# One vision-transformer layer: three-image score blocks, five-pass split products and a fused second projection

### Which function is being tuned?

```python
h = patches @ W.T + b + pos_embed                     # after the class token: (64, 37, 192)
n = layernorm(h)
q, k, v = n @ w_q, n @ w_k, n @ w_v                   # per head, 8 x 96
h = h + softmax(q @ k.T * 96 ** -0.5 + pos_bias(rel_emb)) @ v @ w_o
x = layernorm(h)
normed = ln(x, g1, b1)
scores = sigmoid(normed @ Wr + br)
_, idx = top_k(-scores, 6)
q, kk, v = normed @ Wq + bq, normed @ Wk + bk, normed @ Wv + bv    # 12 heads x 16
attn_out = softmax(q @ kk.T / 4) @ v @ Wo + bo
w = scores / (sum(scores) + 1e-6)
pooled = einsum('bl,bld->bd', w, normed)
mix_out = (normed + scores[..., None] * pooled[:, None]) @ Wm + bm
y = x + where(attn_mask, attn_out, mix_out)
h = h + y + gelu(ln(y, g2, b2) @ W1 + bf1) @ W2 + bf2
```

### Which lines change?

- All blocks of the first attention are three images wide (QUADS x G = 6 units of four heads and one group): 4 score products of up to 111 columns, a mask that holds images apart, added with the bias, four exponentials with their sums, 4 turned blocks, 4 products with the values. The order is all groups of the first four heads, then of the others. The softmax's multiply is on GpSimd.
- Split products take rows 0 to 127 in three passes and rows 128 to 191 stacked twice (high and rest below each other) in two: five passes of 128 rows. The second block's projections and the first feed-forward layer are split too.
- Queries and keys of the second block are one product of 384 columns per group, made for all tokens; values and mix another. Keys are turned and selected queries gathered after it. The mix is one product with a row-weight matrix. The router is a multiply with a sum on VectorE. The feed-forward works on blocks of 222 and 74 rows.
- Positions are added by a matmul; bias windows are read straight from the sums and repeated by a matmul.

```diff
 def values
-    for p, (x, w) in enumerate(((n1_hi, w_v_hi), (n1_lo, w_v_hi), (n1_hi, w_v_lo))):
-        for k in range(2):
-            mm = pe.matmul(pair[V_PAIR[t]][:, quad, 0:QUAD * D1], x[:, k, 2 * t:2 * t + 2]..., w[:, quad, k], ...)
+    pe.matmul(out, n1_hi[:, 0, cols(g)], w_v_hi[:, q], start=True, stop=False)
+    pe.matmul(out, n1_hi[:, 1, cols(g)], w_v_hl[:, q], start=False, stop=False)
+    pe.matmul(out, n1_lo[:, 0, cols(g)], w_v_hi[:, q], start=False, stop=False)
+    pe.matmul(out, n1_lo[:, 1, cols(g)], w_v_hl[:, q], start=False, stop=False)
+    pe.matmul(out, n1_hi[:, 0, cols(g)], w_v_lo[:, q], start=False, stop=True)
 def scores
-    for hd in range(H1):
-        for j in range(2):
-            mm = pe.matmul(..., qk[:, hd, 0, first:first + m], qk[:, hd, 1, first:first + TOK], ...)
+    for i in range(QUAD):
+        hd = q * QUAD + i
+        mm = pe.matmul(bank(SCORE_BANK[q][g], n, i * n, n), qk[:, hd, 0, cols(g)], qk[:, hd, 1, cols(g)], ...)
 def exponent
-    act.activation(exp1[:, t], shifted[:, t], ACT.Exp)
+    for i in range(QUAD):
+        act.activation(exp1[0:n, u, i * n:(i + 1) * n], logits[0:n, u, i * n:(i + 1) * n], ACT.Exp,
+                       bias=negmax[0:n, u, i:i + 1], accum_out=den1[0:n, u, i:i + 1])
 def softmax_norm       # from VectorE to GpSimd
-    dve.tensor_tensor(tile3(probs[:, t, SLOT:]), tile3(exp1[:, t]), den1_inv[:, t]..., ALU.mult)
+    pool.tensor_tensor(probs[0:n, u % RING, 0:QUAD * n]..., exp1[0:n, u, 0:QUAD * n]..., den1_inv[0:n, u]..., ALU.mult)
+def project_2(out, g, w):       # queries_keys2 and values_mix2, in place of keys2, values2, queries2 and router
+    pe.matmul(out, n2_hi[:, g, 0, 0:n], w_b_hi[:, w], start=True, stop=False)
+    pe.matmul(out, n2_hi[:, g, 0, 0:n], w_b_lo[:, w], start=False, stop=False)
+    pe.matmul(out, n2_hi[:, g, 1, 0:n], w_b_hl[:, w], start=False, stop=False)
+    pe.matmul(out, n2_lo[:, g, 0, 0:n], w_b_hi[:, w], start=False, stop=False)
+    return pe.matmul(out, n2_lo[:, g, 1, 0:n], w_b_hl[:, w], start=False, stop=True)
+def router(g):          # on VectorE
+    dve.scalar_tensor_tensor(out=junk[0:n, g], in0=nn2[0:n, g, 0:E], scalar=1.0, in1=w_r[0:n],
+                             op0=ALU.mult, op1=ALU.mult, accum_out=z[0:n, g:g + 1])
 def mix
-    pe.matmul(..., mix_t[0:EC, g, 0], w_m[0:EC, 0], start=True, stop=False)
-    pe.matmul(..., mix_t[:, g, 1], w_m[:, 1], start=False, stop=True)
+    pe.matmul(bank(MIX_BANK, n, 0, E), spread[:, g, 0:n], vm2[:, g, E:], start=True, stop=True)
 def ff1
-    for k in range(2):
-        mm = pe.matmul(ff1_out(g, m), w_ff1[:, k, m * 128:(m + 1) * 128], n3_t[:, g, k, 0:n], ...)
+    pe.matmul(out, w_f_hi[:, w], n3_hi[:, 0, t], start=True, stop=False)
+    pe.matmul(out, w_f_hi[:, w], n3_lo[:, 0, t], start=False, stop=False)
+    pe.matmul(out, w_f_lo[:, w], n3_hi[:, 0, t], start=False, stop=False)
+    pe.matmul(out, w_f_hl[:, w], n3_hi[:, 1, t], start=False, stop=False)
+    pe.matmul(out, w_f_hl[:, w], n3_lo[:, 1, t], start=False, stop=True)
 ScalarE's order
-            round_w_qk(0, 0)
-            copy_v(0)
...
+            copy_rel()
+            round_w_qk(0)
+            round_w_qk(1)
+            copy_v(1)
 TensorE's order
-            scores(0)
-            scores(1)
-            values(2, 1)
...
+            queries_keys(3)
+            scores(0, 0)
+            queries_keys(4)
+            scores(0, 1)
+            queries_keys(5)
+            scores(0, 2)
+            turn_probs(0, 0)
+            scores(1, 0)
+            probs_values(0, 0)
...
```

More of the change, by code:

```diff
@@ L25 @@
 E = 192
[L26 to L30, removed]
+EH = E // 2
+E0, E1 = 128, 64
+EE = E + E1
+PC = CHANNELS * PATCH * PATCH // 128
+IMAGES = (3, 3, 2)
+G = len(IMAGES)
+ROWS = tuple(n * TOK for n in IMAGES)
+AT = tuple(sum(ROWS[:g]) for g in range(G))
 LIVE = BATCH * TOK
-PC = CHANNELS * PATCH * PATCH // 128
+GT = ROWS[0]
 H1, D1 = 8, 96
 QUAD = 4
+QUADS = H1 // QUAD
 QCH = QUAD * D1 // 128
-QUADS = H1 // QUAD
 CHUNKS = QUADS * QCH
 TAIL = 128 - D1
[L39 to L42, removed]
+QV = QUAD * D1
 H2, D2 = 12, 16
-HC = EC // D2
+HC = EH // D2
 SEL = 6
-GS = GB * SEL
-HS = HC * GS
+SLOTS = tuple(n * SEL for n in IMAGES)
+HS = tuple(HC * n for n in SLOTS)
+GS = SLOTS[0]
 FF = 768
@@ L53 @@
 NEG = -1e30
[L54 to L58, removed]
+RELP, TOKP, WIN = 80, 48, 80
+RELW = TOKP + TOK - 1
+WIDE = 96
+MIXP = GT + 1
 CONST, _at = {}, 0
-for _name, _n in (("ident", 128), ("same", GT), ("lower", GT), ("slot", GS), ("headmask", HC), ("apart2", GT),
-                  ("image", GB)):
+for _name, _n in (("ident", 128), ("flip", GT), ("apart", GT), ("same", GT), ("lower", GT), ("slot", GS), ("headq", HC), ("head", HC)):
     CONST[_name] = (_at, _at + _n)
@@ L89, in vit_block @@
         vecs = sb("vecs", [128, VEC_COLS])
[L90 to L93, removed]
+        bq, bk = vecs[0:EH, 0:2], vecs[0:EH, 2:4]
+        br, b_ff1 = vecs[:, 4:5], vecs[:, 5:]
         br_neg = sb("br_neg", [128, 1])
-        warm = sb("warm", [128, 32])
+        rows = sb("rows", [MIXP, len(ROWNAMES), E])
@@ L100, in vit_block @@
-        pos_tok = sb("pos_tok", [GT, E])
+        exp_pos = sb("exp_pos", [RELP, GT + E])
         rel = sb("rel", [RELP, H1, D1])
[L102 to L108, removed]
+        rel_sums, rel_row = sb("rel_sums", [REL, H1]), sb("rel_row", [H1, RELW])
@@ new lines, in vit_block @@
+        windows = sb("windows", [WIN, H1 * TOK])
+        bias_rep = sb("bias_rep", [GT, H1, TOK])
+        bias = sb("bias", [GT, H1, GT])
+        w_v0, w_v1 = sb("w_v0", [E0, QUADS, QV]), sb("w_v1", [E1, QUADS, QV])
+        w_v_hi, w_v_lo, w_v_hl = (sb(n, [128, QUADS, QV], F32R) for n in ("w_v_hi", "w_v_lo", "w_v_hl"))
+        QKW = 2 * QCH * 128
+        w_qk0, w_qk1 = sb("w_qk0", [E0, QUADS, QKW]), sb("w_qk1", [E1, QUADS, QKW])
+        w_qk_hi, w_qk_lo, w_qk_hl = (sb(n, [128, QUADS, QKW], F32R) for n in ("w_qk_hi", "w_qk_lo", "w_qk_hl"))
@@ L146, in vit_block @@
[L146 to L154, removed]
@@ new lines, in vit_block @@
+        junk = sb("junk", [GT, G, E])
+        z, score_e, score_d, score = (sb(n, [GT, G]) for n in ("z", "score_e", "score_d", "score"))
+        less, tied, mine = (sb(n, [GT, G, GT]) for n in ("less", "tied", "mine"))
+        n_less, n_tied, total, total_e, total_inv, share = (
+            sb(n, [GT, G]) for n in ("n_less", "n_tied", "total", "total_e", "total_inv", "share"))
+        sel, unrouted = sb("sel", [GT, G, WIDE]), sb("unrouted", [GT, G])
+        sel_t = sb("sel_t", [WIDE, G, GT])
@@ new lines, in vit_block, with spent @@
+        spread = sb("spread", [MIXP, G, GT])
+        spent_at = [0]
+        def spent(p, *shape):
+            n = 1
+            for d in shape:
+                n *= d
+            lo = spent_at[0]
+            spent_at[0] += n
+            flat = qk_all[0:p, lo:lo + n]
+            return flat.rearrange("p (g n) -> p g n", g=shape[0])
+        qk2, vm2 = spent(GT, G, 2 * E), sb("vm2", [MIXP, G, 2 * E])
+        k2_t = sb("k2_t", [EH + 3, G, 2, GT])
+        q2 = sb("q2", [EH, G, 2, GS])
+        q2_heads = sb("q2_heads", [EH + 3, G, 2, HS[0]])
@@ L223, in vit_block @@
[L223 to L228, removed]
@@ L602, in _ @@
+            load(0)
+            load(1)
+            load_pos()
+            copy_h(0)
+            round_w_v(0)
+            round_n1(0)
+            round_w_v(1)
+            round_n1(1)
+            copy_h(1)
+            copy_v(0)
+            round_n1(2)
+            copy_h(2)
+            copy_rel()
+            round_w_qk(0)
+            round_w_qk(1)
             copy_v(1)
@@ L882, in _ @@
+            invert_den1(0, 2)
+            copy_pt(0, 1)
+            softmax_max(1, 1)
+            invert_den1(1, 0)
+            negate_br()
+            copy_pt(0, 2)
+            split_w_b()
+            copy_pt(1, 0)
+            invert_den1(1, 1)
+            softmax_max(1, 2)
+            split_w_f()
+            copy_pt(1, 1)
             residual1(0)
-            copy_ctx1(2)
-            copy_pt(3)
-            ln2(0)
+            invert_den1(1, 2)
+            gain2(0)
+            router(0)
@@ L900, in _ @@
+            bias_k2(0)
+            split_n2(1)
+            q2_by_head(0)
+            residual1(2)
+            max_2(0)
+            scored(1)
+            gain2(2)
+            router(2)
+            invert_den2(0)
+            route(1)
+            split_n2(2)
+            copy_vm2(1)
+            share_scores(1)
+            scored(2)
+            bias_k2(1)
+            own_ctx2(0)
+            q2_by_head(1)
             route(2)
-            softmax_2(0)
-            sum_scores(1)
-            q2_by_head(1)
@@ L966, in values @@
[L966 to L986 removed]
+                    if g == 0:
+                        pe.wait_ge(ld_pos, 16)
@@ new lines, in tokens, with turn @@
+                    pe.matmul(out, exp_pos[:, 0:n], exp_pos[:, GT:], start=False, stop=True).then_inc(tok_done, 1)
+            def turn(out, src, ready, g, n):
```

(162 more changed lines are left out.)

1560 lines of the change are left out of this document (773 added, 787 removed).

### Where does the old version spend its time?

How to read it: one execution, slowest core, us unless ns; L and a number is a source line. 1 busy time by engine, 2 the same in 40 slices (tenths; PEclk the granted TensorE clock), 3 DMA queues, 4 the chain that set the end, 5 groups by cost and what they waited for, 6 DMA issues and landing times.

```text
span 104.8 us, 2033 instructions; the slowest of 8 cores (101.9 to 104.8 us)
## 1 busy us (share of the span) xinstructions
PE 93.1 (89%) x762; PEld 82.9 (79%) x762; DVE 50.6 (48%) x144; ACT 38.3 (37%) x109; POOL 39.7 (38%) x80
## 2 busy tenths in 40 slices
PE   6537894696899999999999999999999999999980
PEld 5335693384899998988999999999886668799960
DVE  0000429489334444886574525677867844150100
ACT  0400003753523341621331232485664585526220
POOL 7930024174870000511200807287478872072000
PEclk9999999999669999999999999999999999999999
DMA  1999999578789200000000000000000000001100
GB/s 14 255 209 232 230 223 225 151 225 141 196 186 285 65 0 6 0 0 3 6 0 0 0 6 0 0 3 0 3 0 6 0 0 0 0 6 33 33 0 22
DMA packets 3851, 7.24 MB, mean 69 GB/s; under 512 B 1369, under 2 KB 2401, under 8 KB 3842
## 3 DMA queue, kind: packets, MB, share of 16 engines
q1 hardware_dynamic: 3282, 6.29, 25.1%
q10 hardware_dynamic: 560, 0.83, 3.2%
HBM read 6.89 MB, written 0.34 MB: 69 GB/s over the span
## 4 chain that ended last, share of the span: by engine, by line
PE 69%; DMA 12%; DVE 8%; ACT 3%; issue 2%; SPq 2%; POOL 1%; DVEq 0%
DMA rel<-in_rel 12%; PE pair L1010 12%; PE pair L1074 8%; PE pair L1198 8%; PE pair L1210 6%; PE pair L1058 5%; PE pair L984 4%; PE pair L1023 4%; PE pair L1043 4%; DVE n L672 2%; PE pair L1119 2%; PE pair L1113 1%; PE pair L1144 1%; PE pair L1176 1%; PE pair L1170 1%
## 5 line engine op out<-in xcount | busy, mean ns | idle before, releaser
L954 PE MATMUL pair<-w_tok,x_t 128*111 128x192 f32 x36 | 9.3, 418 | 3.8 <-DMA x_t<-in_x_t 3.8
L954 PEld LDWEIGHTS pair<-w_tok,x_t 128*111 128x111 f32 x36 | 7.6, 231 | 5.4 <-DMA x_t<-in_x_t 4.1
L429 POOL TENSOR_TENSOR logits<-logits,rowmax 101x296 f32<-101x296 f32 x4 | 2.7, 682 | 17.3 <-DVE rowmax L710 17.3
L1074 PE MATMUL pair<-w_o,ctx_t 96*111 96x192 f32 x48 | 9.1, 332 | 0.0
L1198 PE MATMUL pair<-qk,w_ff 96*128 96x111 f32 (+1 forms) x72 | 8.7, 275 | 0.3 <-ACT qk L562 0.3
L1198 PEld LDWEIGHTS pair<-qk,w_ff 96*128 96x128 f32 x72 | 8.5, 192 | 0.5 <-issue 0.5
L700 DVE COPY qk<-pair 32x608 f32<-32x608 f32 x6 | 4.8, 794 | 7.9 <-PE pair L1010 7.9
L1074 PEld LDWEIGHTS pair<-w_o,ctx_t 96*111 96x111 f32 x48 | 7.5, 175 | 0.1
L583 ACT ACTIVATE x_t<-pair,vecs 128x111 f32<-128x111 f32 (+1 forms) x18 | 4.9, 341 | 6.4 <-PE pair L1198 6.4
L501 ACT COPY qk<-pair 96x608 f32<-96x608 f32 x6 | 4.0, 663 | 8.1 <-PE pair L1010 8.1
L1210 PE MATMUL pair<-w_ff,x_t 128*111 128x192 f32 (+1 forms) x36 | 6.8, 333 | 0.0
(11 more groups left out here) (152 smaller groups left out, 215.0 us busy)
## 6 DMA issues: line engine op xcount, KB each, us to landing
w_qk<-in_w_qk SPq DMA_DIRECT2D x2, 576.0 KB, 13.9
w_ff<-in_w_ff SPq DMA_DIRECT2D x2, 576.0 KB, 6.3
w_back<-in_w_back SPq DMA_DIRECT2D x1, 720.0 KB, 7.2
x_t<-in_x_t SPq DMA_DIRECT2D x2, 333.0 KB, 11.3
w_tok<-in_w_tok ACTq DMA_DIRECT2D x2, 288.0 KB, 7.1
w_v<-in_w_v SPq DMA_DIRECT2D x2, 288.0 KB, 12.9
w_o<-in_w_o SPq DMA_DIRECT2D x1, 576.0 KB, 5.0
x_t<-in_x_t SPq DMA_DIRECT2D x2, 166.5 KB, 7.3
```

What stands on the lines that cost most here:

```text
L954: mm = pe.matmul(bank(TOK_BANK[g], GT, 0, E), x_t[:, g, c], w_tok[:, c], start=(c == 0), stop=(c == PC - 1))
L1074: mm = pe.matmul(bank(WO_BANK[g], GT, 0, E), ctx1_t[:, hd, cols_of(g)], w_o[:, hd], start=(hd == 0), stop=(hd == H1 - 1))
```

### How fast was the old version?

| | before |
|---|---|
| median of 3 runs (range) | 105.85 us (105.41 to 107.29) |
| profiled execution, its span | 104.8 us, core 6, the slowest of 8 (101.9 to 104.8) |
| TensorE busy | 93.1 us, 89% |
| VectorE, ScalarE, GpSimd busy | 50.6, 38.3, 39.7 us |
| moved by DMA | 7.24 MB, 3851 packets |
| chain that ended last | PE 69%, DMA 12%, DVE 8%, ACT 3% |

### What did the forecast say?

The prediction took TensorE's chain of matmuls from 26.7 us on as the bound: 105.85 - 7 (TensorE) + 1.5 (later keys) + 1.5 (stalls) - 1 (earlier transfers, fewer end gaps) = about 101 us, 8 in 10 between 96.5 and 106.5.

### Faster or slower?

Run time went up by 4.7%.

The changed kernel took 111.16 us (median of 4 runs, 110.29 to 116.31), the kernel before beside it 106.57 us (median of 4, 105.41 to 107.66). The ratio is 1.047, 95% interval 1.031 to 1.064: slower by about 5 us, and outside the forecast range of 96.5 to 106.5.

A forecast was written before the change was run, and what follows sets the result against it.

The forecast's parts named there:

- Passes taken off TensorE count, as long as what feeds them keeps up.: Whole kernel: TensorE's run of matmuls from 26.7 us on sets the end, so removing passes there shortens the time.
- fewer passes for values, keys and queries and for probabilities times values: First attention on TensorE: values save 3.4 us, keys and queries 1.9, probabilities times values 1.2.
- a later start of the keys: First attention: values stand before keys and w_qk's rounding waits for the turned bias, so keys start some 1.5 us later.
- stalls by the exponentials: First attention: 24 exponentials with sums, 13 us of ScalarE, cost perhaps 1.5 us of stalls.
- Keys and queries: First attention: 60 passes of nearly the same width in place of 72 that took 12.14 us, saving 1.9 us.
- The exponentials: First attention, ScalarE: each costs 0.345 us plus 0.198 for its sum; 24 of them make 13 us.
- Feed-forward: First feed-forward layer, 8.0 us before: 60 passes at 0.11 to 0.17 us each, saving 0 to 1.4 us.
- TensorE's savings there are kept only in part: Second block: VectorE gets about 9 us of small steps per group, nearly the block's whole length, limiting TensorE's gain.
- the whole 7 us off TensorE: Whole kernel: TensorE's savings less its added work, about 7 us, subtracted in full from 105.85 us.
- The rival: Three-image softmax and VectorE's second-block chain set the pace; TensorE idles 10 us more, 109 us; chance of slower 0.16.

### Why was the prediction wrong?

**The main cause of the measured outcome: the second block, which grew from 18.9 to 27.8 us on core 1 (end of the first attention to the first feed-forward matmul; 18.9 to 19.0 and 27.5 to 28.0 us over all eight cores), with TensorE at half clock in its last 16 us and on into the feed-forward.** Counted by the products that belong to it, and not by their place in TensorE's list, it grew by 8.4 us ("by work" below). Two losses were shown by taking them away. A GpSimd subtraction of weights, 1.80 us long, behind a shorter GpSimd step, held VectorE in a one-column step (2.37 us in place of 0.16); with this subtraction moved ahead, where it lengthens another VectorE step by only 0.44 us, and nothing else changed, the kernel went from 1.047 of the old time to 1.013. TensorE's clock fell to 0.50 from 75 to 95 us after a stretch in which it had been busy 2.12 of 5 us; with 36 dummy matmuls in its waits and nothing else changed the clock stayed at 1.00 and four runs took 106.39 to 109.07 us where they had taken 110.29 to 116.31. With the subtraction moved and 20 dummies in place of 36 it took 104.56 us, 0.983 (0.979 to 0.987) of the kernel before. So these two made up about 6 us of 111.2 (6.6 between the medians, 5.8 between the lowest runs), and without them the change is a small gain. The split between the two is not exact, since 20 dummies without the moved step were not run.

Part of the clock's loss may be of the change's own making: the kernel before had three dummy matmuls in its second block (at 74.2 and 81.9 us on its slowest core) and held 1.00 there, and the changed kernel has none. Whether those three would have held it was not run.

Point by point:

- *"Passes taken off TensorE count, as long as what feeds them keeps up."* The condition decided, and it did not hold. The chain was 69% TensorE before and 52% after; VectorE went from 8 to 21%.
- *The first attention: fewer passes for values, keys and queries and for probabilities times values; 1.5 us lost to a later start of the keys and 1.5 to stalls by the exponentials.* Right in direction: it ended 4.0 us earlier on core 1, some 5.5 by work. The keys began at 24.7 us, not after 26.7, so the later start did not come. Keys and queries were forecast to save 1.9 us, priced by a run of 72 passes in 12.14 us; in that run twelve passes (27.1 to 30.2 us) stood at half clock, 0.25 us apart, and the others 0.145. Afterwards they came 0.135 us apart, about 8.1 us for 60, with one wait of 0.9, so the saving was some 3 us: larger than forecast, in part because a slow stretch went unseen. The exponentials took what was forecast (8.8 us and 4.5 for their sums, forecast 13), but the stalls were larger than 1.5: TensorE was idle for 2.44 us until GpSimd's multiply ended the first block's softmax, the clock of the next stretch, 40 to 45 us, was 0.66, and a second collision of a weight subtraction on GpSimd with one on VectorE (2.70 us in place of 1.38) made it wait another 1.17.
- *Feed-forward: 0.11 to 0.17 us a pass, 0 to 1.4 us saved.* At the full clock the passes of 222 and of 74 columns both came 0.11 us apart, the lower end of the forecast: 6.7 us for 60 where the old 72 took 8.1, a saving of about 1.4. (The stage went from 16.3 to 12.6 us, but 2.1 of the 16.3 were products and turns of the second block.) In the kernel as changed 22 of its 60 passes ran at half clock on the slowest core, 0.21 us apart, and the stage took 14.5 us on core 1: the saving was gone.
- *Second block: "TensorE's savings there are kept only in part", by VectorE's small steps.* This is the step that failed. The forecast still expected a saving there, and its sum took the whole 7 us off TensorE and had no term for what VectorE would take back; the block measured as a loss of 8.9 us, 8.4 by work. The forecast saw VectorE's load (about 9 us per group; busy 21.7 of the 27.8 us) but gave no price to a GpSimd operation beside it and had no term at all for the clock.
- *The rival: "the softmax of whole three-image blocks and VectorE's chain in the second block set the pace, TensorE idles 10 us more, 109 us", with 0.16 for slower.* Its time is close to the 111.2 us measured, its mechanism only in part. TensorE did stand idle 6.8 us more on the slowest cores (11.7 to 18.5), in the second block mostly behind VectorE, but the softmax did not keep the first attention from ending earlier, and in the second block single long steps and the half clock counted, which the rival does not name. That the number came close is partly luck.
- VectorE's total did not set the time one for one. Two of its steps per group moved to ScalarE (2.1 us less busy, the bias of the values left out) gave nothing on top of the moved subtraction and the 20 dummies (0.989 against 0.983). ScalarE's busy time rose by 2.2 us, and its new step stood on the chain for 0.54 us, so this is no proof that VectorE's small steps cost nothing.

Two pages say beforehand what the runs then showed. The Trainium skill, "SBUF — State Buffer", section "SBUF: two separate sides", says that VectorE operations with two operands in on-chip memory and GpSimd operations that read it exclude each other for a whole instruction. The trace agrees: 2.35 us for one column beside an addition of 0.60 and a subtraction of 1.80 us, and when VectorE came earlier the next such step took 2.74 us. Beside the moved subtraction a step with both operands in on-chip memory took 0.82 us in place of 0.38, and one that reads an accumulator kept its 0.39. The Trainium skill, "TensorE: Matmul & The Clock Gate", section "What's actually happening", says that the clock has two levels, 1.2 and 2.4 GHz, chosen by how busy the engine has been. The trace agrees: 0.50 for 20 us after the thin stretch, 1.00 when the same stretch was filled.

What stays open: why the second block is still 24.3 us against 18.9 (4.9 more by work) with the clock held and the long step gone, and how the remainder splits between alternation of engines, the table load of 1.28 us and the dummies, 3.7 us of which stand in the chain. Open too are what the second collision, in the first attention, costs, and whether the old kernel's three dummies would have held the clock.

### What carries over to other kernels?

When a change takes work from TensorE and gives small steps to another engine in the same stage, ask first whether TensorE will then wait there, because one thin stretch can halve its clock for everything up to the next closed run of matmuls: here 20 us. When a change rewrites the order, look whether dummies of the old order fall away with it. Look for long GpSimd operations with operands in on-chip memory beside a chain of VectorE steps, and place them where VectorE reads from the accumulators or waits; taking work off VectorE here only moved the collision. Fill the waits that are left with dummies, but fit their number to the wait: with ten ahead of one product the moved subtraction gained nothing, and with four there and 20 in all the kernel took 104.56 us.

### What did the runs show of the hardware?

- In the changed kernel the clock stayed at 0.50 with TensorE busy 4.97 of 5 us in 75 to 80 and 3.9 of 5 in the next two rows; it came back at 95 us, in the run of matmuls without waits that starts at 90.2.
- It can fall behind much shorter waits than one of 2.1 us: with the subtraction moved, TensorE was busy 3.88 of 5 us in 70 to 75, the longest wait there was 0.75 us, and the next row stood at 0.51. In another place 3.83 of 5 us left it at 1.00.
- One-pass products of 128 x 128 weights came 0.11 us apart both with 222 and with 74 columns at the full clock, and 0.21 us apart at half, so the width did not set their pace.
- The same VectorE step with one column took 0.16 us with no GpSimd step beside it, 0.59 beside an addition of 0.60 us, and 2.36 beside that addition and a subtraction of 1.80.
